# Order of the first feed-forward tile in a fused AdaLN block: the rest of one addition, x of tile 2, and the gate-up result ahead of x of tile 3

## The diff under test

On VectorE, `quantise_x(2, 0)` moves from the last group to behind the first chunk of `hidden` of tile 0 and the first two additions; the second chunk of `hidden` and the other two additions go ahead of `x_lo(2, 0)`. In tile 0 all three compute engines have an order of their own: the steps of the hidden result stand first, and the steps of x of tile 3 stand in between and behind. TensorE's and the DMA queue's programs are the same as before.

```diff
 # GpSimd
                 def tile(i, p, b, first, last, b3, b4):
+                    if b == 0 and first:
+                        h_scales(0, 0)
+                        ffn_shifts(4, 0)
+                        ffn_adaln(4, 0, 0)
+                        xq(3, 1, 0)
+                        return
 # ScalarE
                 groups(act, group)
+                silu(0, 0, 0, 0)
                 steps_of_x(2, 0)
-                silu(0, 0, 0, 0)
+                silu(0, 0, 0, 1)
                 x_hi(2, 0)
 
                 def tile(i, p, b, first, last, b3, b4):
+                    if b == 0 and first:
+                        silu(0, 0, 0, 2)
+                        steps_of_h(0, 0)
+                        ffn_apply(4, 0)
+                        silu(1, 1, 0, 0)
+                        h_hi(0, 0)
+                        steps_of_x(3, 1)
+                        x_hi(3, 1)
+                        return
 # VectorE
                         x_lo(1, 1)
                         first_stats(3)
-                        quantise_x(2, 0)
                     weights(3)
 
                 groups(dve, group)
                 dve.wait_ge(wT_loaded, 16 * W_TURNS * (NGA - 1))
                 hidden(0, 0, 0, 0)
+                add_x(NGA - 1, (0, 1))
+                quantise_x(2, 0)
+                hidden(0, 0, 0, 1)
+                add_x(NGA - 1, (2, 3))
                 x_lo(2, 0)
 
                 def tile(i, p, b, first, last, b3, b4):
-                    if isinstance(i, int) and i == 0:
-                        add_x(NGA - 1, (0, 1))
+                    if b == 0 and first:
+                        hidden(0, 0, 0, 2)
+                        h_max(0, 0)
+                        ffn_stats(4, 0)
+                        h_scale(0, 0)
+                        h_recip(0, 0)
+                        h_largest(0, 0)
+                        h_power(0, 0)
+                        ffn_mean_var(4, 0)
+                        h_y(0, 0)
+                        x_max(3, 1)
+                        x_scale(3, 1)
+                        x_recip(3, 1)
+                        h_magic(0, 0)
+                        h_round(0, 0)
+                        h_quantised(0, 0)
+                        x_y(3, 1)
+                        hidden(1, 1, 0, 0)
+                        h_lo(0, 0)
+                        x_magic(3, 1)
+                        x_round(3, 1)
+                        x_lo(3, 1)
+                        return
                     hidden(i, p, b, 1)
-                    if isinstance(i, int) and i == 0:
-                        add_x(NGA - 1, (2, 3))
                     hidden(i, p, b, 2)
```

## The program it belongs to

```python
h = _layernorm(x) * (1 + ca) + sa
x = x + ga * attn(h, W_qkva, gamma)          # q * scan(sigmoid(a), kv)
h = _layernorm(x) * (1 + cb) + sb
def fp4_linear(x, w):
    return einsum('bsk,nk->bsn', fp4_quant_dequant(x), fp4_quant_dequant(w))
gate, y = fp4_linear(h, w_gate), fp4_linear(h, w_up)     # 512 -> 1408
x = x + gb * fp4_linear(silu(gate) * y, w_down)          # 1408 -> 512
```

## Baseline

| what | before |
|---|---|
| median of three runs | 2030.3 us |
| the profiled execution's own time | 2029.9 us |
| its span in the profile | 2027.6 us |
| granted TensorE clock, mean | 0.983 |
| TensorE matmul busy | 1947.3 us (96%) |
| VectorE busy | 1705.7 us (84%) |
| ScalarE busy | 626.6 us (31%) |
| GpSimd busy | 1211.9 us (60%) |
| TensorE's waits for transposing DMAs ahead of the down product | 18.1 us in two waits |

### Profiler output for the unedited kernel

The page is one execution under the profiler, slowest core; times in us unless marked ns, Lnnn a source line. Parts: engine busy times, 40 slices in busy tenths (PEclk is TensorE's granted clock), DMA queues, the critical chain, the costliest instruction groups (busy, mean ns, idle before and its releaser), DMA issues.

```text
span 2027.6 us, 27098 instructions
## 1 busy us (share of the span) xinstructions
PE 1947.3 (96%) x9401; PEld 930.6 (46%) x9401; DVE 1705.7 (84%) x2080; ACT 626.6 (31%) x878; POOL 1211.9 (60%) x1083
## 2 busy tenths in 40 slices
PE   4889999999999999999999999999999999999996
PEld 2334444444444444444444444444444444444442
DVE  4767676868767999999999999999999999999974
ACT  2234343433322323233233233332332333323321
POOL 2245454646444667677677676676776766767721
PEclk7999999999999999999999999999999999999998
DMA  7945646464643343333433433434334334333242
GB/s 252 292 112 160 183 130 172 141 174 130 180 111 99 68 103 70 83 91 70 91 84 70 104 70 81 95 71 89 87 70 102 73 77 98 70 86 88 65 85 49
DMA packets 417867, 219.26 MB, mean 108 GB/s; under 512 B 356214, under 2 KB 356226, under 8 KB 417804
## 3 DMA queue, kind: packets, MB, share of 16 engines
q1 hardware_dynamic: 417804, 218.44, 43.1%
HBM read 96.48 MB, written 33.57 MB: 64 GB/s over the span
## 4 chain that ended last, share of the span: by engine, by line
PE 81%; DVE 6%; SPq 4%; DMA 3%; issue 3%; POOL 2%; ACT 1%; POOLq 0%; DVEq 0%; ACTq 0%
PE bank L892 44%; PE bank L913 22%; PE bank L839 14%; SPq L355 2%; SPq L419 2%; DMA arena<-arena 1%; PE bank L864 1%; DVE arena L963 1%; DVE arena L1072 1%; DMA arena<-in_L_attn_W_qkva_dram 1%; DMA arena<-in_L_ffn_w_down_dram 1%; DMA arena<-in_L_ffn_w_up_dram 1%; POOL arena L508 1%; POOL arena L506 0%; DVE arena L1099 0%
## 5 line engine op out<-in xcount | busy, mean ns | idle before, releaser
L892 PE MATMUL bank<-wgu_hi,arena 128*128 128x512 f16 (+1 forms) x3072 | 870.0, 362 | 0.0
L892 PE MATMUL bank<-wgu_lo,arena 128*128 128x512 f16 (+1 forms) x1536 | 555.5, 362 | 0.0
L839 PE MATMUL bank<-arena,wq_hi 128*128 128x512 f16 x1536 | 463.5, 384 | 15.2 <-DMA arena<-arena 8.4
L913 PE MATMUL bank<-wd_hi,arena 128*128 128x512 f16 x1408 | 432.4, 381 | 18.1 <-DMA arena<-arena 18.1
L892 PEld LDWEIGHTS bank<-wgu_hi,arena 128*128 128x128 f16 x3072 | 300.8, 98 | 308.1 <-issue 0.5
L839 PE MATMUL bank<-arena,wq_lo 128*128 128x512 f16 x768 | 294.2, 383 | 0.0
L913 PE MATMUL bank<-wd_lo,arena 128*128 128x512 f16 x704 | 268.5, 381 | 0.0
L839 PEld LDWEIGHTS bank<-arena,wq_hi 128*128 128x128 f16 x1536 | 151.0, 99 | 196.5 <-issue 17.5
L603 POOL TENSOR_TENSOR arena<-arena 128x512 f32<-128x512 f32 x64 | 154.1, 2408 | 123.9 <-DVE arena L1241 123.9
L913 PEld LDWEIGHTS bank<-wd_hi,arena 128*128 128x128 f16 x1408 | 138.5, 98 | 187.3 <-DMA arena<-arena 14.0
L892 PEld LDWEIGHTS bank<-wgu_lo,arena 128*128 128x128 f16 x1536 | 150.4, 98 | 153.9 <-issue 0.2
(11 more groups left out here) (129 smaller groups left out, 2602.9 us busy)
## 6 DMA issues: line engine op xcount, KB each, us to landing
arena<-in_L_attn_x_dram SPq DMA_DIRECT2D x32, 1024.0 KB, 6.4
arena<-x_scratch SPq DMA_DIRECT2D x128, 256.0 KB, 3.2
x_scratch<-arena SPq DMA_DIRECT2D x16, 1024.0 KB, 4.4
out_dram<-arena SPq DMA_DIRECT2D x64, 256.0 KB, 3.0
arena<-in_L_wmod_dram SPq DMA_DIRECT2D x6, 1024.0 KB, 8.8
arena<-in_L_attn_W_qkva_dram SPq DMA_DIRECT2D x1, 3072.0 KB, 15.1
wgu_hi<-in_L_ffn_w_gate_dram SPq DMA_DIRECT2D x1, 2816.0 KB, 13.5
wgu_lo<-in_L_ffn_w_up_dram SPq DMA_DIRECT2D x1, 2816.0 KB, 10.4
```

Of the source, the lines that this page charges most:

```text
L839: last = pe.matmul(dst[m % 2][:, :].rearrange("p (j t) -> p j t", j=NJ), w[:, k, at], uT[p][:, half, :, k, :], start=(n == 0), stop=(n == ...
L892: last = pe.matmul(dst[n][:, 0:w], xT[p][:, half, k, :], wt[:, k, cut], start=(m == 0), stop=(m == 3 * KD - 1))
L913: last = pe.matmul(d_bank[p][:, :], hT[p][:, half, k, :], wt[:, k, :], start=(m == 0), stop=(m == 3 * KF - 1))
```

## Timing with the edit

About level: a run takes 0.27% less time than it did.

| what | before | after |
|---|---|---|
| median of 14 runs each, taken side by side | 2031.82 us | 2026.19 us |
| ratio after to before | | 0.9973, 95% interval 0.9961 to 0.9985 |
| the profiled execution's own time | 2029.9 us | 2025.31 us |
| its span in the profile | 2027.6 us | 2023.1 us |
| granted TensorE clock, mean | 0.983 | 0.985 |

The ratio says 5.5 us (3.0 to 7.9). The executions of one kernel differ by several us. In the profiles most of the difference lies ahead of the feed-forward part: its first gate-up matmul started at 624.54 us in the profile of before, at 625.48 in that of after, and between 620.57 and 628.81 in those of the experiments. So the part that the change acts on is measured inside each trace, from that matmul, which is called the start of the stage here, to the first matmul of the down product of tile 1. This time is called D.

What follows compares the result with a forecast made beforehand. TensorE was taken to bound the feed-forward part except at its start, with waits of 3.3 and 4.8 us. Tile 1's down product at 689.3 against 693.01 gave 3.7 us, up to 5, taken as 4.0: 2026.3 us, within 2023.8 to 2029.3.

Steps and rivals of the forecast that it cites:

- The wait for the additions vanishes: At the start of the feed-forward part, TensorE's 3.3 us wait for the first additions should nearly vanish.
- That alone is not yet time gained: Ending TensorE's wait gains no time by itself; VectorE's third chunk of hidden comes at 643.0 us instead of 645.93.
- Only these can be won: At the feed-forward start, only TensorE's waits of 3.3 and 4.8 us can be won; its own work is untouched.
- The third chunk of hidden 2.9 us sooner, h_lo of tile 0 ending at 659.5 us, its down product 5 us sooner: In tile 0, third chunk of hidden at 643.0 us, h_lo ending near 659.5 instead of 664.6, down product near 665.
- A new wait of 2 us ahead of gate-up of tile 2, off the path: TensorE waits about 2 us for hidden of tile 1 ahead of gate-up of tile 2; the transposed result comes later.
- TensorE would be at the down product of tile 1 at 688 us: TensorE itself would reach tile 1's down product at 688 us, ahead of that product's forecast start at 689.3.
- The lead is not all kept: Round trip of x of tile 3 ends VectorE's pass; tile 1 starts about 663.7 us, its down product 689.3, against 693.01.
- The size: Gain for the whole kernel: 3.7 us, or up to 5 if VectorE's pass has fewer gaps; taken as 4.0.
- What is gained by tile 2 stays: From tile 2 on VectorE's pass of 20 us is shorter than TensorE's 21.4 us per tile, so the gain stays.

## Looking back

### Why the prediction held in its time, and what its account missed

The main cause of the measured outcome, 2026.19 us against 2031.82 (ratio 0.9973), is that VectorE makes the last group's additions sooner and so comes sooner through the hidden result of the first tile. Before, TensorE waited 3.30 us for the additions, VectorE then stood idle for 4.00 us until TensorE had done its third chunk of gate-up, and the down product of tile 0 waited for VectorE's result. (VectorE's work on a tile goes from the multiplication of its gate and up chunks, `hidden`, to `h_lo`, its last step ahead of the transposition.) From the first gate-up matmul of the feed-forward part to the down product of tile 1 passed 68.47 us before and 63.62 after, 4.85 us less, and at the last down product 4.80 us of this were left. With the additions and x of tile 2 moved alone that stretch was 3.33 us shorter; the new order within tile 0 brought another 1.52 us on top of this. Without the sooner additions the new order made it 1.68 us shorter, but the down product of tile 2 came only 0.02 us sooner than before: the clock had fallen behind a new wait of 2.44 us, and the slow matmuls took the gain back.

The low clock was part of the loss before. With no instruction moved, and only the two waits filled with idle matmuls, the granted clock stayed at 1.00 and the stretch was 2.92 us shorter. This cannot be added to the 3.33 us of the sooner additions, as both take away the slow matmuls behind the first wait. With the whole change no work of TensorE is on the chain of waits from 620 us to the down product of tile 1: TensorE got there 2.45 us before the transposed hidden result. The 1.55 us that the waits filled saved between the down products of tiles 0 and 1 would have fitted into these 2.45 us (an estimate from the traces). Behind that wait the clock counts again. It stayed full there in the trace after, and fell behind a wait of 2.44 us with the new order alone, which cost 1.66 us. The prediction had no term for this, so it was lucky that the clock held; that it holds in every execution is not shown.

- **The wait for the additions vanishes.** Right. The 3.3 us are gone from TensorE's timeline.
- **"That alone is not yet time gained": VectorE, and not TensorE's wait, decides what the sooner additions bring, 2.9 us at the third chunk of hidden, and the steps of x of tile 3 moved behind add 1.5 to 2 us.** Right in kind, and the first term was too small. With the additions and x of tile 2 moved alone, the third chunk of hidden came 4.02 us sooner into the stage and the down product of tile 0 3.91 us; the whole change brought that product 5.90 us sooner, so 1.99 us are the order's. That kernel took 2025.74 us (ratio to before 0.9971).
- **"Only these can be won", the waits of 3.3 and 4.8 us.** This step failed. The matmuls behind the waits ran slower: the eight transposes behind the first took 1.97 us before, 1.25 with the waits filled and 1.04 after the change, and from tile 0's down product to tile 1's passed 22.94 us before and 21.39 with the waits filled. The granted clock was 0.67 of full in the five us behind the second wait, 1.00 after the change. The low clock was not in the sum as something to be gained. Behind the wait of 4.8 us the matmuls of 512 columns started 0.38 us apart at first and then 0.42 to 0.43, later 0.21 to 0.22. The Trainium skill ("TensorE: Matmul & The Clock Gate", Part 1, Wait — 56ns, not 53.3ns?) gives starts 426.7 ns apart for a 512-column matmul at 1.2 GHz and 215.7 at 2.4, and the trace agrees.
- **The third chunk of hidden 2.9 us sooner, h_lo of tile 0 ending at 659.5 us, its down product 5 us sooner.** Nearly right, and the terms themselves give 659.7 to 660.2 us for h_lo (664.6 less 2.9 and 1.5 to 2). The third chunk came 3.4 us sooner when both are counted from the start of the stage, h_lo ended at 659.76 in a trace whose stage began 0.94 us later, and the down product came 5.90 us sooner into the stage.
- **A new wait of 2 us ahead of gate-up of tile 2, off the path.** Right: 2.05 us, and the wait for the transposed result stands behind it.
- **TensorE would be at the down product of tile 1 at 688 us.** It was there at 686.65, as its slow matmuls were gone. This did not change the forecast time, since the transposed hidden result came later.
- **The lead is not all kept, because x of tile 3 ends VectorE's pass with a round trip.** Right, and shown by a run: VectorE was idle 1.90 us there, tile 1 started at 663.64 us (forecast 663.7) and its down product at 689.10 (forecast 689.3). With the last two steps of x of tile 3 put into tile 1, the wait ahead of that down product fell from 2.45 to 0.45 us, the stretch by 2.03 us more, and the kernel took 2022.12 us.
- **The size.** 4.0 us were forecast; the trace gives 4.85, the runs 5.5 (3.0 to 7.9). That the forecast 2026.3 us and the measured 2026.19 are so near is luck: the forecast started from 2030.3 us for the kernel before, which took 2031.82 beside the new one. VectorE's way to tile 1 was put about 1.0 us too long against the start of the stage (39.2 us against 38.16), half of it ahead of the third chunk and half in the pass of tile 0. Why that pass was shorter than forecast stays open. In it h_round and h_quantised of tile 0 took 1.62 us each, 2.27 and 2.57 before, but x_y of tile 3 took 1.76 us and h_lo 2.03, 0.69 and 1.61 before.
- **What is gained by tile 2 stays.** Right: behind the down product of tile 1 neither trace has a wait of TensorE until the last tile, and a tile takes TensorE 21.38 us in both.

Not tried: the additions moved sooner with the waits filled as well, which would tell how much of that part's 3.33 us is the clock; and more profiles of the same kernels, which would tell how often the clock falls behind a wait of 2.4 us.

### What to carry to other kernels

Read the start of a stage engine by engine: where one engine waits for a second that waits for the first, a small operation moved ahead (here two additions of 0.7 us) can shift the whole chain, not only the wait that it ends. Count a wait of TensorE with the slower matmuls behind it, and look up the granted clock there; filling the wait with matmuls that nobody reads is a cheap test of how much of the loss that is. Let a stretch that is compared end behind the slow matmuls and not at the wait: one that ended at a wait of 2.44 us showed 1.68 us of gain, and one tile later 0.02 us were left. After reordering, follow the chain of waits again: here it had moved from TensorE to a round trip over two other engines, whose last steps could go into the next tile for 2 us more.

### What the runs showed of the hardware that was not expected

The length of a wait alone does not say whether TensorE's clock falls. With the whole change the matmuls behind waits of 1.81 and 2.45 us started at full clock. With the order within tile 0 alone the first matmul behind a wait of 2.44 us took 0.61 us, the granted clock was 0.66 in the five us from 695 us, and the next down product came 1.66 us later than behind an undisturbed clock (23.04 us against 21.38). Behind 2.76 us the eight transposes took 1.26 us, as with the waits filled (1.25), and the clock fell a little later, to 0.72 in the first stretch below.

```profile
645.00:650.00 5.00, 5.00 (x23) 2.63 (x22) 0.45 (x2) 0.58 (x1) 0.00 (x0) 0.72 0.57 208
...
695.00:700.00 5.00, 4.40 (x13) 1.68 (x14) 4.85 (x10) 2.94 (x4) 4.76 (x6) 0.66 0.74 208
```

GpSimd's smallest operations took about as long as the VectorE operation beside them. After the change, a multiply of 128x1 took 1.66 us while VectorE was in a 1.63 us operation on 128x1408. In the next tile the same multiply took 0.60 us beside a VectorE operation of 0.69 us on 128x512, and its shortest time in the trace is 0.19 us (timeline of GpSimd, after):

```profile
650.54 1.66 POOL L565 TENSOR_TENSOR arena<-arena 128x1 f32<-128x1 f32 x1
652.28 1.58 POOL L567 TENSOR_TENSOR arena<-arena,minus_one 128x1 f32<-128x1 f32 x1
...
669.03 0.60 POOL L565 TENSOR_TENSOR arena<-arena 128x1 f32<-128x1 f32 x1
```

The Trainium skill ("SBUF — State Buffer", Who interferes with whom) says that a VectorE instruction with two inputs in SBUF contends with a GpSimd instruction that reads SBUF. The rows agree: the first two multiplies ran beside h_magic and h_round, which both read two SBUF tensors.
